# A first layer rebuilt as one pipeline over sequences, in one block with the deep layers

**Profiler page.** How to read it: one execution, slowest core, us unless ns; L and a number is a source line. 1 busy time by engine, 2 the same in 40 slices (tenths; PEclk the granted TensorE clock), 3 DMA queues, 4 the chain that set the end, 5 groups by cost and what they waited for, 6 DMA issues and landing times.

```text
span 3706.5 us, 114170 instructions
## 1 busy us (share of the span) xinstructions
PE 3615.8 (98%) x45088; PEld 2691.2 (73%) x45088; DVE 3149.4 (85%) x5584; ACT 2841.7 (77%) x5624; POOL 2597.2 (70%) x2328
## 2 busy tenths in 40 slices
PE   6999969999999999999999999999999999999998
PEld 4777637777777777777777777777777777777776
DVE  3243379999999999999999999999999999999995
ACT  2588547788877888777887778887788877888776
POOL 1233368787777777787777777777777787777772
PEclk7599889999999999999999999999999999999999
DMA  1000112222122211222111222121221221121111
GB/s 35 1 0 0 54 36 54 51 55 52 42 56 51 54 46 50 53 52 54 49 50 49 53 54 52 36 63 49 56 52 38 52 60 49 49 62 43 49 49 40
DMA packets 61801, 171.34 MB, mean 46 GB/s; under 512 B 9504, under 2 KB 21504, under 8 KB 60928
## 3 DMA queue, kind: packets, MB, share of 16 engines
q1 hardware_dynamic: 61312, 164.58, 17.3%
HBM read 21.93 MB, written 4.19 MB: 7 GB/s over the span
## 4 chain that ended last, share of the span: by engine, by line
PE 84%; issue 1%; POOL 1%; DVE 1%; ACT 0%; POOLq 0%; DVEq 0%; ACTq 0%
PE bank L826 11%; PE bank L768 9%; PE bank L807 9%; PE bank L842 9%; PE bank L1173 8%; PE bank L719 8%; PE bank L791 7%; PE bank L721 6%; PE bank L720 6%; PE bank L1186 4%; PE bank L785 3%; PE bank L1141 1%; PE bank L1156 1%; PE bank L1130 1%; POOL rotbuf L1080 0%
## 5 line engine op out<-in xcount | busy, mean ns | idle before, releaser
L1080 POOL TENSOR_TENSOR rotbuf<-mbuf 128x512 f32<-128x512 f32 x768 | 969.9, 1274 | 508.0 <-PE bank L768 321.8
L1094 POOL TENSOR_TENSOR rotbuf<-rotbuf,rs 128x512 f32<-128x512 f32 x768 | 787.6, 1047 | 66.4 <-DVE rs L1010 66.4
L944 DVE TENSOR_REDUCE ss<-sq 128x8 f32<-128x512 f32 x768 | 516.4, 677 | 159.9 <-ACT sq L866 159.2
L1104 POOL TENSOR_TENSOR probs<-probs,rden 128x768 f32<-128x768 f32 x384 | 564.9, 1471 | 121.5 <-DVE rden L1046 121.5
L963 DVE TENSOR_TENSOR mbuf<-bank,table 128x512 f32<-128x512 f32 x768 | 528.2, 688 | 13.6 <-issue 0.2
L964 DVE TENSOR_TENSOR mbuf<-bank,table 128x512 f32<-128x512 f32 x768 | 522.7, 681 | 0.0
L866 ACT ACTIVATE sq<-bank 128x512 f32<-128x512 f32 x768 | 458.0, 596 | 53.1 <-PE bank L721 20.4
L826 PEld LDWEIGHTS bank<-probs_t,vbuf 96*64 96x64 f32 x12288 | 390.9, 138 | 144.3 <-issue 104.1
L886 ACT ACTIVATE kbuf<-bank 128x512 f32<-128x512 f32 x384 | 217.9, 592 | 347.7 <-PE bank L768 347.7
L768 PE MATMUL bank<-ident,rotbuf 128*128 128x128 f32 x3072 | 451.8, 274 | 15.5 <-DVE mbuf L964 8.6
L719 PE MATMUL bank<-weights,inputs 128*128 128x512 bf16 x1152 | 442.9, 385 | 13.7 <-DVE mbuf L964 6.9
(11 more groups left out here) (108 smaller groups left out, 6482.1 us busy)
## 6 DMA issues: line engine op xcount, KB each, us to landing
vbuf<-v_stage SPq DMA_DIRECT2D x192, 384.0 KB, 4.5
vbuf<-v_stage SPq DMA_DIRECT2D x192, 256.0 KB, 3.9
vbuf<-v_stage SPq DMA_DIRECT2D x96, 128.0 KB, 4.4
stage<-in_wqkv SPq DMA_DIRECT2D x36, 256.0 KB, 5.5
weights<-in_wo SPq DMA_DIRECT2D x6, 512.0 KB, 6.8
weights<-in_x_t SPq DMA_DIRECT2D x1, 2048.0 KB, 7.4
out_t<-weights SPq DMA_DIRECT2D x1, 2048.0 KB, 8.3
weights<-out_t SPq DMA_DIRECT2D x1, 2048.0 KB, 9.9
```

The source lines that it names most:

```text
L1080: e.tensor_tensor(b.rot[:, u, :], b.m1[:, u % 2, :], b.m2[:, u % 2, :], ALU.add).then_inc(s.rotated, 1)
L1094: e.tensor_tensor(v, v, r, ALU.mult).then_inc(s.scaled, 1)
L1104: e.tensor_tensor(probs, probs, b.rden[:, p % 2, :].unsqueeze(2).broadcast_to([P, 8, BLOCK_K]), ALU.mult).then_inc(s.probs, 1)
```

**Starting point.**

- time, median of 3 runs (lowest, highest): 3707.5 us (3681.3, 3719.96)
- profiled execution: time, span: 3708.4 us, 3706.5 us
- granted TensorE clock, mean over the span: 0.972
- busy share of the span: PE, DVE, ACT, POOL: 98%, 85%, 77%, 70%
- first norm's first matmul: 13.22 us
- memset of the value buffer: 49.23 to 56.11 us
- first and last work of the first layer's attention: 56.79 and 434.31 us
- second norm's first matmul: 435.06 us

**Task.**

```python
x = x + _L0_attn_ref(_layernorm(x), w_qkv, b_qkv, w_proj, b_proj)   # first layer: 16 heads of 8, windows of 32
x = x + _L0_ffn_ref(_layernorm(x), ...)                            # 6 x (attention, 16 heads of 64; gated ffn)

def _layernorm(x, axis=-1, eps=1e-05):
    m = jnp.mean(x, axis=axis, keepdims=True)
    v = jnp.var(x, axis=axis, keepdims=True)
    return (x - m) / jnp.sqrt(v + eps)

# in _L0_attn_ref, a query window of 32 sees 64 keys:
qkv = x @ w_qkv.T + b_qkv
dots = einsum('bhgqd,bhgkd->bhgqk', qw, kw) * SCALE      # masked where a key is outside the sequence
out = einsum('bhgqk,bhgkd->bhgqd', softmax(dots), vw)
return out.reshape(b, n, c) @ w_proj.T + b_proj
```

**Modification.** The first norm, the first layer's attention and the second norm become one pipeline: slot k begins the first norm of sequence k, makes the scores of sequence k-2, the values of k-3 and the second norm of k-4. It stands in one block with the deep layers, with no barrier between them; the deep layers' inputs wait for a counter of normed sequences instead, and TensorE enters the deep layers when all sixteen are there. The attention works on pairs of quads (eight heads, both score banks), with the deep layers' way of softmax: VectorE subtracts the row maxima, one exponential takes 768 columns, VectorE sums. In the scores, matmuls of two row groups alternate. The reciprocal square root starts from a logarithm and an exponential on ScalarE and one refinement on VectorE; it is spread over the partitions by a matmul with the identity. The bias of the values moves behind the attention. The memset of the value buffer moves to the block of the loads. The loop over sequences is written out. GpSimd splits the first deep weights in slots 4 to 9.

```diff
-class Geometry:
...
-def pe_scores(e, g, s, b, m, c, par):
...
-def act_exp(e, g, s, b, m, c, par):
...
-def sequences(e, first_n, slot):
...
-class NormSems:
...
+FIRST_RING = (
+    ("v", 1, -3), ("mean", 1, -4), ("mean", 0, 0), ("rstd", 0, -1), ("v", 0, -2),
+    ("q", 0, -1), ("out", 0, -3), ("k", 0, -1), ("rstd", 1, -4),
+)
+FIRST_SPLIT_FROM = 4
...
+def first_slots(reach, slot):
+    low, high = reach
+    for k in range(-high, SEQS - low):
+        slot(first_spots(k))
...
+def pe_first_mean(e, s, b, at, ahead, n):
...
+    pe_first_wait_bank(e, s, at, "mean", n)
+    if n == 1:
+        e.wait_ge(s.residual, k.c[1] + 1)
+    e.matmul(first_bank(b, "mean", n)[:, 0:N_TOK], b.inv_dim[:, :], b.X1[:, k.cols], start=True, stop=True).then_inc(s.mean[n], 1)
+def pe_first_variance(e, s, b, at, ahead, n):
...
+    e.wait_ge(s.squares[n], k.c[1] + 1)
+    for t in range(2):
+        mm = e.matmul(first_bank(b, "mean", n)[:, N_TOK + t:N_TOK + t + 1], b.f_sq[n][:, P * t:P * (t + 1)], b.inv_dim[:, 0:1],
+                      start=True, stop=True)
+    mm.then_inc(s.variance[n], 1)
+def pe_first_rstd(e, s, b, at, ahead, n):
...
+    pe_first_wait_bank(e, s, at, "rstd", n)
+    e.wait_ge(s.refined[n], k.c[REFINE_OPS] + REFINE_OPS)
+    for t in range(2):
+        spread = b.f_rs[n][:, t:t + 1].broadcast_to([P, P])
+        mm = e.matmul(first_bank(b, "rstd", n)[:, P * t:P * (t + 1)], spread, b.ident[:, :], start=True, stop=True)
+    mm.then_inc(s.rstd[n], 1)
+def pe_first_scores(e, s, b, at, ahead, p):
...
+    t, pair = divmod(p, 2)
+    e.wait_ge(s.shifted, k.c[PAIRS] + p)
+    if p == 0:
+        e.wait_ge(s.q_copied, k.c[1] + 1)
+        e.wait_ge(s.k_copied, k.c[1] + 1)
+    mask = b.maskb[:, t, :].unsqueeze(1).broadcast_to([P, 4, BLOCK_K])
+    for side in range(2):
+        e.matmul(b.scores[side][:, 0:4 * BLOCK_K].rearrange("p (h k) -> p h k", h=4), b.identb[:, :], mask,
+                 start=True, stop=False, skip_group_check=True)
+    for j in range(4):
+        for half, side in ((0, 0), (1, 1), (0, 1), (1, 0)):
+            blk, r = 2 * t + half, slice(32 * (2 * pair + side), 32 * (2 * pair + side) + 32)
+            mm = e.matmul(b.scores[side][64 * half:64 * half + 64, BLOCK_K * j:BLOCK_K * (j + 1)],
+                          b.q0[r, k.par, j, BLOCK_Q * blk:BLOCK_Q * (blk + 1)],
+                          b.k0[r, k.par, BLOCK_Q * blk:BLOCK_Q * blk + BLOCK_K], start=False, stop=j == 3, skip_group_check=True)
+    mm.then_inc(s.scores, 1)
+def pe_first_values(e, s, b, at, ahead, p):
...
+    t, pair = divmod(p, 2)
+    e.wait_ge(s.pt_copied, k.c[PAIRS] + (p + 1))
+    if pair == 0:
+        e.wait_ge(s.out_copied, k.c[2] + t)
+        e.wait_ge(s.v_copied, k.c[2] + (t + 1))
+    for half in range(2):
+        for j in range(4):
+            for side in range(2):
+                row = 32 * (2 * pair + side)
+                col = 512 * side + P * j + BLOCK_Q * half
+                mm = e.matmul(b.out[row:row + 32, P * t + BLOCK_Q * half:P * t + BLOCK_Q * (half + 1)],
+                              b.v[:, k.par, 2 * t + half, P * j + row:P * j + row + 32],
+                              b.deep_ptf[:, p % 2, col:col + BLOCK_Q], start=j == 0, stop=j == 3)
+    mm.then_inc(s.pv_full, 1)
+def act_first_seed(e, s, b, at, ahead, n):
...
+    e.wait_ge(s.var_kept[n], k.c[1] + 1)
+    e.activation(b.f_na[n][:, :], b.f_nx[n][:, :], ACT.Ln).then_inc(s.logged[n], 1)
+    e.wait_ge(s.rstd[n], k.c[1])
+    e.wait_ge(s.logged[n], k.c[1] + 1)
+    e.activation(b.f_rs[n][:, :], b.f_na[n][:, :], ACT.Exp, scale=-0.5).then_inc(s.seeded[n], 1)
+def act_first_exp(e, s, b, at, ahead, p):
...
+    e.wait_ge(s.shifted, k.c[PAIRS] + (p + 1))
+    probs = b.deep_probs[:, p % 2, :, :]
+    e.activation(probs, probs, ACT.Exp, scale=SCALE0).then_inc(s.exps, 1)
+def dve_first_max(e, s, b, at, ahead, p):
...
+    e.wait_ge(s.scores, k.c[PAIRS] + (p + 1))
+    e.tensor_reduce(b.dmax[:, p % 2, :].rearrange("p (b h) -> p b h", b=2),
+                    b.score_pair.rearrange("p b (h k) -> p b h k", h=4), AX_X, ALU.max).then_inc(s.row_max, 1)
+def dve_first_shift(e, s, b, at, ahead, p):
...
+    e.wait_ge(s.row_max, k.c[PAIRS] + (p + 1))
+    e.wait_ge(s.pt_full, k.c[PAIRS] + (p - 1))
+    e.tensor_tensor(b.deep_probs[:, p % 2, :, :].rearrange("p (b h) k -> p b h k", b=2),
+                    b.score_pair.rearrange("p b (h k) -> p b h k", h=4),
+                    b.dmax[:, p % 2, :].rearrange("p (b h) -> p b h", b=2).unsqueeze(3).broadcast_to([P, 2, 4, BLOCK_K]),
+                    ALU.subtract).then_inc(s.shifted, 1)
+def dve_first_sum(e, s, b, at, ahead, p):
...
+    e.wait_ge(s.exps, k.c[PAIRS] + (p + 1))
+    e.wait_ge(s.probs, k.c[PAIRS] + (p - 1))
+    e.tensor_reduce(b.den[:, p % 2, :], b.deep_probs[:, p % 2, :, :], AX_X, ALU.add).then_inc(s.row_sum, 1)
+    e.wait_ge(s.row_sum, k.c[PAIRS] + (p + 1))
+    e.reciprocal(b.rden[:, p % 2, :], b.den[:, p % 2, :]).then_inc(s.recip, 1)
+def dve_first_norm(e, s, b, at, ahead, n):
...
+    e.wait_ge(s.rstd[n], k.c[1] + 1)
+    if n == 0:
+        e.wait_ge(s.q_full, k.c[1] - 1)
+        e.wait_ge(s.k_full, k.c[1] - 1)
+        e.wait_ge(s.v_full, k.c[2] - 2)
+        dst = b.x0[:, k.par, LEAD:LEAD + N_TOK]
+    else:
+        dst = b.X[:, k.cols]
+    e.tensor_tensor(dst, b.f_xc[n][:, k.par, :], first_bank(b, "rstd", n)[:, 0:N_TOK], ALU.mult).then_inc(s.normed[n], 1)
+def pool_first_weights(e, b, k):
+    piece = k.m - FIRST_SPLIT_FROM
+    if 0 <= piece < STAGE_PIECES:
+        pool_split_attention(e, b.deep, b, 0, piece)
...
+def pe_first_slot(e, s, b, at):
+    pe_first_transpose(e, s, b, at, -3, 1)
+    pe_first_values(e, s, b, at, -3, 0)
+    pe_first_v(e, s, b, at, -3, 1)
+    pe_first_mean(e, s, b, at, -4, 1)
+    pe_first_scores(e, s, b, at, -2, 0)
+    pe_first_transpose(e, s, b, at, -3, 2)
+    pe_first_values(e, s, b, at, -3, 1)
+    pe_first_mean(e, s, b, at, 0, 0)
+    pe_first_rstd(e, s, b, at, -1, 0)
+    pe_first_variance(e, s, b, at, -4, 1)
+    pe_first_scores(e, s, b, at, -2, 1)
+    pe_first_transpose(e, s, b, at, -3, 3)
+    pe_first_variance(e, s, b, at, 0, 0)
+    pe_first_v(e, s, b, at, -2, 0)
+    pe_first_values(e, s, b, at, -3, 2)
+    pe_first_q(e, s, b, at, -1)
+    pe_first_scores(e, s, b, at, -2, 2)
+    pe_first_transpose(e, s, b, at, -2, 0)
+    pe_first_values(e, s, b, at, -3, 3)
+    pe_first_project(e, s, b, at, -3)
+    pe_first_k(e, s, b, at, -1)
+    pe_first_scores(e, s, b, at, -2, 3)
+    pe_first_rstd(e, s, b, at, -4, 1)
+def dve_first_slot(e, s, b, at):
+    dve_first_max(e, s, b, at, -2, 0)
+    dve_first_shift(e, s, b, at, -2, 0)
+    dve_first_centre(e, s, b, at, 0, 0)
+    dve_first_variance(e, s, b, at, -4, 1)
+    dve_first_norm(e, s, b, at, -1, 0)
+    dve_first_sum(e, s, b, at, -2, 0)
+    dve_first_max(e, s, b, at, -2, 1)
+    dve_first_variance(e, s, b, at, 0, 0)
+    dve_first_shift(e, s, b, at, -2, 1)
+    dve_first_refine(e, s, b, at, 0, 0)
+    dve_first_sum(e, s, b, at, -2, 1)
+    dve_first_max(e, s, b, at, -2, 2)
+    dve_first_shift(e, s, b, at, -2, 2)
+    dve_first_refine(e, s, b, at, -4, 1)
+    dve_first_residual(e, s, b, at, -3)
+    dve_first_sum(e, s, b, at, -2, 2)
+    dve_first_max(e, s, b, at, -2, 3)
+    dve_first_shift(e, s, b, at, -2, 3)
+    dve_first_norm(e, s, b, at, -4, 1)
+    dve_first_centre(e, s, b, at, -3, 1)
+    dve_first_sum(e, s, b, at, -2, 3)
...
@@ act_input_of, deep layers
     if k.layer > 0:
         e.wait_ge(s.ff_residual, k.c[1] - SEQS + 1)
+    else:
+        e.wait_ge(s.x_ready, FIRST_N + k.seq + 1)
...
@@ build
             @block.vector
             def _(dve):
+                dve.memset(vbuf[:, :], 0.0)
                 dve.wait_ge(loaded, 16 * len(loads))
...
-        layer_norm("ln0", False)
-        with nc.Block() as block:
-            @block.vector
-            def _(dve):
-                dve.memset(vbuf[:, :], 0.0)
...
-        layer_norm("ln1", True)
         with nc.Block() as block:
             @block.sync
             def _(sp):
                 sp_deep_credit(sp, s1)
+                for i in range(STAGE_PIECES):
+                    sp_stage_attention(sp, s1, b, 0, i)
+                sp_late_weights(sp, s1, b, 0)
+                sp.wait_ge(s0.residual, FIRST_N + SEQS)
+                sp.dma_start(out_t, b.X1[:, :]).then_inc(s1.outer_stored, 16)
                 sp.wait_ge(s1.outer_stored, 16)
+                sp.wait_ge(s1.x_ready, s1.first_done)
                 sp_deep_layers(sp, s1, b)
...
             @block.tensor
             def _(pe):
+                pe_first_credit(pe, s0)
                 pe_deep_credit(pe, s1)
+                pe_first_layer(pe, s0, b)
+                pe.wait_ge(s1.x_ready, s1.first_done)
                 pe_deep_layers(pe, s1, b)
...
             @block.vector
             def _(dve):
+                dve_first_credit(dve, s0)
                 dve_deep_credit(dve, s1)
+                dve_first_layer(dve, s0, b)
```

(290 more changed lines are left out.)

388 lines of the change are left out of this document (100 added, 288 removed).

**After the run.** The kernel now needs 3.7% less time.

The changed kernel takes 3565.9 us (median of four runs, 3559.2 to 3566.4) against 3704.8 us (3681.3 to 3720.0): a ratio of 0.963, 95% interval 0.957 to 0.968, 139 us less. In the two profiled executions the spans are 3557.4 and 3706.5 us; that of the changed kernel is the fastest of its four runs, so the traces differ by 149 us, more than the medians.

What follows compares the result with a forecast made beforehand. TensorE was taken to bound the attention: 16 x 21 = 336 us, plus 13 loading, 12 fill, 20 drain and 25 half clock, put the first deep matmul at about 406 us, 78 us earlier; 3628 us predicted, range 3590 to 3675.

Steps and rivals of the forecast that it cites:

- waits on the score banks: In each first-layer slot, waits on the single pair of score banks: 21 us allowed where TensorE needs about 19 us.
- a half-clock stretch: At the start of the first layer, a stretch at half clock as in the kernel before: 25 us.
- The direction and the removed norms: Ahead of the deep layers, both stand-alone norms, about 93 us, and the memset leave the path; faster by over 1% 0.83.
- The scores: In the first layer's attention, scores alternate row groups; four pairs save some 3.7 us for each sequence.
- The slot: In the first layer, about 19 us of TensorE; VectorE's 15 us should hide; 21 us allowed, 16 slots make 336.
- filling and draining: At both ends of the first layer's pipeline: 12 us to fill and 20 us to drain.
- The case of a layer at half clock throughout: First layer: waits hold TensorE at half clock, slots about 33 us, end at 3805 us; slower by over 1% 0.05.

**Why the prediction was wrong.**

The changed kernel took 139 us less, where some 78 were forecast. In the profiled executions the first deep matmul comes at 336.1 us instead of 483.6, 147.5 us earlier, and the deep layers behind it take as long as ever (3221.3 and 3222.9 us). TensorE is busy for 97 to 98% of the middle of the first layer in both kernels and sets its time, and the gain has three main causes:

- the scores: with the kernel before's way of making them put back (a mask and 16 matmuls of one row group, then the same of the other), the kernel takes 60 us more;
- the norms: by themselves they filled about 93 us, the memset between counted in, and with the norms left out of the pipeline it is only 44 us faster, so moving them in is worth some 49 us;
- the half-clock stretch of the attention, which is gone: some 43 us, worked out below and isolated by no run.

The three are estimates that overlap a little. A slot, in what follows, is the time in which the pipeline takes in one sequence, and a pair is eight heads, four pairs a slot.

Two terms of the forecast's sum failed: 2 us a slot for waits on the score banks, and 25 us for a half-clock stretch.

- **The direction and the removed norms: right.** The prediction said that both norms, about 93 us with the memset, leave the path. From the first norm matmul to the first mask it went from 49.7 to 10.6 us, and from the last scores to the first deep matmul from 59.4 to 17.4 us: 81 us less. Not all of that is the norms' own work: the second norm of the kernel before ran in part at the lower clock (a mean of 512 tokens took 2.05 us at 440 us, against 1.10 in the first norm). Inside the pipeline the norms were priced at 2.7 us of TensorE a slot; with them left out a slot is 16.43 us instead of 18.81, so 2.4 us, and 38 us in sixteen slots.
- **The scores: the size right, most of the reason missed.** The prediction put a saving of 3.7 us a slot down to alternating row groups. With the two batches of 16 put back, a slot is 22.41 us, 3.6 more, and the time 60 us more. But with 32 records in one go, one row group after the other, the cost is only 1.5 us a slot and 23 us: the larger part, 37 us, is that 32 records follow one pair of masks instead of 16 each. The prediction set 0.88 us for 16 in one row group against 0.83 us for 32 alternating ones, two rows that differ in both things, so the size came right. Two batches of 16 take 1.62 us without their masks, 32 in one go 1.20: some 0.42 us of a batch's 0.81 is paid once a batch. In alternating order the 32 take 0.82 us. On this the Trainium skill, "TensorEngine Tiling (Array Packing)", section Key Properties, says "Different tiles can execute LdWeights and Matmul in parallel"; the trace agrees, with 0.82 us for 32 records that alternate against 1.20 us for 32 that don't.
- **The slot: mis-sized by the allowance for waits.** TensorE's sum was put at about 19 us and 2 us were added for waits on the single pair of score banks. The full slots are 18.81 us, and TensorE's only wait in them is 0.56 us, for ScalarE's copy of the attention's outputs: VectorE's maximum and subtraction, 0.93 and 0.96 us, fit under TensorE's other work, and no time is lost at the score banks. The length can be had from parts: 19.9 us a sequence in the kernel before at full clock, plus 2.4 for the norms, less 3.6 for the scores, makes 18.7. The sixteen sequences took 291.8 us from the first mask to the last scores where 336 were forecast: 44 us, the largest part of the miss. Sixteen slots of 18.81 instead of 21 us are 35 of them; the other 9 are the first and last sequences, which take less than a full slot.
- **The half-clock stretch: a term that the pipeline doesn't have.** The prediction carried over 25 us for a stretch at half clock at the start, as in the kernel before. In the pipeline the durations are those of the lower clock, 1.56 us for a pair's scores, only up to about 32 us, which lies in its filling, and the granted clock is 1.00 in every window from 60 to 315 us. Nor does idle time alone bring the long stretch: 16.5 us of it put in ahead of the first scores cost 11 us in all and was followed by some 16 us at the lower clock; 19.1 us in the middle were followed by 6 us. The kernel before, with its idle time ahead of the attention cut from 11.1 to 2.1 us, was still at 0.5 from 60 to 107 us, and once more from 349 to 397 us with no pause over 0.4 us ahead of it. So the attention in quads can lose the clock in steady work. In the profiled execution of the kernel before, its sixteen sequences took 361.3 us instead of 318 at full clock (16 times 19.9): some 43 us that the change gives back.

Together: 406 us forecast for the first deep matmul less 44 for the slots, 25 for the clock and about 1 for filling and draining is 336. The case of a layer at half clock throughout, which was to put the end at 3805 us, didn't come.

What stays open is which property of the attention in quads lets the clock fall. Three things, each put into the pipeline by itself, don't bring the long stretch: the kernel before's order and batches of the scores (granted clock 1.00 from 60 to 380 us), the lack of the norms' matmuls (1.00 from 60 to 280 us), and idle time. How many matmuls TensorE makes doesn't tell the two kernels apart either: with the two batches it is 1187 in 80 us of the pipeline, in the kernel before 1249. Nor do short pauses: the pipeline has one of 0.56 us a slot, the kernel before one of some 0.4 us a sequence. Other differences, such as transposes four at a time and the places of the projections, were not tried one by one. The 43 us come from the rates of one execution, and they may differ in others: thirteen runs of the kernel before on one chip took 3676.9 to 3720.7 us, with a mean granted clock of 0.970 to 0.982.
